# The fold of a quarter's rows and the copy of the rows, one slot later

### Which function is being tuned?

```
scores = einsum('bhqd,bhkd->bhqk', q, k) / sqrt(dk)
p_ = softmax(where(mask, scores, -1e32)) * mask          # causal
distcum = cumsum(p_)
dist = sqrt(clip((disttotal - distcum) * pos, 0))
total_effect = clip(exp(dist * gamma), 1e-5, 1e5)
scores = where(mask, scores * total_effect, -1e32)
p = softmax(scores)
out = einsum('bhqk,bhkd->bhqd', p, v)
```

### Which lines change?

`ROWS`, the delay of the fold, goes from 14 to 15, and `KEEP`, that of the row copy, from 15 to 16. The bank for the folded rows is now chosen against the last tile of the unit transposed in the new slot, and the transposes that wait for the row copy are those of the unit one later. The `ot` copy (`OUT`) stays at 14.

```diff
--- before.py
+++ after.py
@@ -50,7 +50,7 @@
 LOG, ROOT, EFFECT = 5, 8, 10
 SCORES2, WEIGH, SHIFT = 10, 11, 11
 SUM, EXP2 = 12, 13
-OUT, ROWS, KEEP = 14, 14, 15
+OUT, ROWS, KEEP = 14, 15, 16
 TINY = 1e-30
 FAR_OFF = 1e30
 CLEARED = NU + sum(n > 0 for n in PAD) + 1
@@ -89,7 +89,7 @@
 
 def rows_bank(q):
 
-    return (tiles_of((4 * q + 5) % NU)[-1] + 1) % 2
+    return (tiles_of((4 * q + 6) % NU)[-1] + 1) % 2
 
 
 def alone(eng, sem):
@@ -730,7 +730,7 @@
         def pe_transposes(pe, m, before, u):
 
             pe.wait_ge(sem("shifted"), m.n * NU + u + 1)
-            if u % 4 == 2 and (u > 2 or not first(m)):
+            if u % 4 == 3 and (u > 3 or not first(m)):
                 pe.wait_ge(sem("o"), m.n * NQ + u // 4)
             for k in tiles_of(u):
                 _, j0, n = TILES[k]
```

### What did one profiled run look like?

One profiled execution on the slowest core, in us unless ns is written; L12 is line 12 of the kernel. 1 busy time (PEld: TensorE's weight loads), 2 busy tenths in 40 slices (PEclk: granted clock), 3 DMA queues, 4 the chain that ended last, 5 costly groups with the idle time before them and its releaser, 6 DMA issues. The chain is left out here.

```text
span 3859.0 us, 85051 instructions
## 1 busy us (share of the span) xinstructions
PE 3387.7 (88%) x31424; PEld 1781.2 (46%) x31424; DVE 3427.8 (89%) x5924; ACT 3158.8 (82%) x4921; POOL 2672.9 (69%) x2616
## 2 busy tenths in 40 slices
PE   6888868889888889888889898988888988987898
PEld 2333324454445444444445444454445444554443
DVE  5677689999999999999999999999999999996676
ACT  1222259999999999999999999999999999997344
POOL 0111148888888888888888888888888888886000
PEclk9999979999999999999999999999999999999899
DMA  3222210000000000000000000000000000000121
GB/s 101 71 66 59 62 37 17 17 17 17 17 17 17 18 19 18 19 17 18 17 17 17 17 17 17 17 17 17 17 17 17 19 18 17 19 18 9 47 51 35
DMA packets 222299, 102.10 MB, mean 26 GB/s; under 512 B 174528, under 2 KB 191296, under 8 KB 221376
## 3 DMA queue, kind: packets, MB, share of 16 engines
q1 hardware_dynamic: 221888, 96.67, 10.3%
HBM read 66.22 MB, written 30.41 MB: 25 GB/s over the span
## 5 line engine op out<-in xcount | busy, mean ns | idle before, releaser
L875 POOL TENSOR_TENSOR xe<-xe,far 128x1024 f32<-128x1024 f32 (+15 forms) x1024 | 1321.6, 1291 | 321.3 <-DVE xe L850 302.7
L850 DVE TENSOR_TENSOR_SCAN xe<-wide,zero 128x1024 f32<-128x1024 f32 (+15 forms) x1024 | 1310.3, 1280 | 3.5 <-issue 0.2
L687 PE MATMUL wide<-ks,qs 96*64 96x512 bf16 (+7 forms) x6144 | 850.0, 338 | 317.2 <-DVE xe L850 138.0
L805 ACT ACTIVATE wide<-wide,negmax 128x1024 f32<-128x1024 f32 (+15 forms) x1024 | 769.4, 751 | 63.8 <-DVE negmax L841 58.2
L841 DVE TENSOR_REDUCE negmax<-wide 128x1 f32<-128x1024 f32 (+15 forms) x1024 | 735.7, 718 | 91.1 <-PE wide L689 86.7
L866 POOL TENSOR_SCALAR xe<-xe,max 128x1024 f32<-128x1024 f32 (+15 forms) x1024 | 737.3, 720 | 71.0 <-DVE max L822 70.6
L800 ACT ACTIVATE xe<-xe,rtot 128x1025 f32<-128x1025 f32 (+15 forms) x1024 | 753.4, 833 | 0.0
L822 DVE CUSTOM_DVE_ANT_0 xe<-xe,wide 128x1024 f32<-128x1024 f32 (+15 forms) x1024 | 725.2, 708 | 19.3 <-issue 4.0
L714 PE MATMUL bank<-pt,vals 128*18 128x128 f32 x9216 | 642.7, 284 | 0.2
L794 ACT ACTIVATE xe<-xe 128x1090 f32<-128x1090 f32 x512 | 604.9, 1181 | 0.0
L780 ACT ACTIVATE xe<-xe 128x1090 f32<-128x1090 f32 x512 | 600.6, 1173 | 0.0
(11 more groups left out here) (161 smaller groups left out, 3552.9 us busy)
## 6 DMA issues: line engine op xcount, KB each, us to landing
qs<-qk_parts SPq DMA_DIRECT2D x384, 48.0 KB
ks<-qk_parts SPq DMA_DIRECT2D x384, 48.0 KB
qk_parts<-part SPq DMA_DIRECT2D x96, 128.0 KB, 2.4
xe<-in_xT SPq DMA_DIRECT2D x32, 256.0 KB, 3.9
value_rows<-va SPq DMA_DIRECT2D x64, 72.0 KB, 1.7
vals<-value_rows SPq DMA_DIRECT2D x64, 72.0 KB, 1.8
attended_rows<-o SPq DMA_DIRECT2D x128, 36.0 KB
os<-attended_rows SPq DMA_DIRECT2D x32, 144.0 KB, 3.0
```

The lines of the kernel that those rows point to most:

```text
L687: pe.matmul(dst[g * R:(g + 1) * R, lo:hi], qs[m.p][g][:, q:q + R], ks[m.p][g][:, lo:hi], start=True, stop=hi < w)
L805: act.activation(s1[u % 2][:, 0:WIDTH[u]], s1[u % 2][:, 0:WIDTH[u]], ACT.Exp, bias=negmax[:, m.p, u:u + 1]).then_inc(sem("exp1"), 1)
L850: dve.tensor_tensor_scan(behind(m, u)[:, ::-1], s1[u % 2][:, 0:WIDTH[u]][:, ::-1], zero[:, 0:1].to_broadcast([P, WIDTH[u]]), 0.0, ALU.add, ...
L875: pool.tensor_tensor(span(m, u), span(m, u), far[:, m.s, T - WIDTH[u]:T], ALU.mult).then_inc(sem("far"), 1)
```

### How fast was the old version?

| | before |
|---|---|
| median of 3 runs | 3864.97 us (3864.83 to 3872.72) |
| the profiled execution | 3860.85 us, span 3859.0 us |
| TensorE (PE) busy | 3387.7 us, 88% |
| VectorE (DVE) busy | 3427.8 us, 89% |
| ScalarE (ACT) busy | 3158.8 us, 82% |
| GpSimd (POOL) busy | 2672.9 us, 69% |

### What happened to the run time?

New time over old: 1.0738, so slower.

| | before | after |
|---|---|---|
| median | 3865.67 us (3864.83 to 3872.72, 4 runs) | 4153.42 us (4140.68 to 4157.0, 4 runs) |
| profiled execution, span | 3859.0 us | 4150.9 us |
| ratio to before | | 1.0738, 95% interval 1.0717 to 1.0759 |

The account below looks back on a forecast made before the run. VectorE was taken to set the pace in the attention stage. A loss of 1.2 us a quarter (0.85 to 1.5) over 256 quarters, 305 us, gave 4170 us, range 4030 to 4290; slower by over 0.2% had 0.91.

Parts of the forecast that it names:

- The main cause: TensorE's order in the new slot: the fold stands between value products and wide first scores, delaying VectorE; 1.2 us a quarter.
- The fold's length: On TensorE between products and first scores in the new slot: the fold takes 1.07 us, from 1903.35 to 1904.42.
- The wait for ScalarE: Ahead of the moved fold: its new bank waits for ScalarE's exponential; loss up to 1.5 us a quarter, without it about 0.85.
- The row copy falls into the gap: On VectorE ahead of the delayed reduction: the row copy's 0.228 us is hidden in the wait, lowering the loss.
- Taking the fold from its old place gives nothing: Old slot, narrow first scores: the fold delays nothing there, so removing it gives VectorE only the row copy's 0.23 us.
- VectorE sets the pace: Attention stage: VectorE, busy 766.02 of 800 us, bounds the kernel and hardly ever waits for ScalarE, busy 772.60.
- The way to the other side: After first stalls TensorE and ScalarE run ahead, hiding the moved fold: 3845 us; little weight, faster by over 0.2% given 0.05.

### Why was the prediction right?

The forecast was 4170 us, range 4030 to 4290; 4153.42 us was measured.

- **The main cause**, as forecast: the fold of a quarter's rows, moved one slot later, stands in TensorE's order ahead of wide first scores that VectorE needs at once, and VectorE, which sets the pace, waits for it in every quarter (284.9 us ahead of the row copies against 3.8 us before, 256 times). With the fold put behind the first scores, in the same slot and with the same bank and wait, and the row copy behind the reduction, the kernel took 3934.91 us in place of 4153.42; part of this is a higher clock, and in stretches of 50 us at full clock VectorE was busy 47.42 us, against 44.64 in the changed kernel and 49.08 before, so 63% of the loss is gone at an equal clock. With the row copy alone behind the reduction it took 4474.44 us, and was slower at an equal clock too (VectorE busy 40.89 of 50 us against 42.30, at a clock of 0.90). So what must move is the fold on TensorE; moving the copy on VectorE alone does not help. The fold alone behind the scores was not measured.
- **The fold's length**, taken as 1.07 us a quarter: it takes 1.04 us in the new slot. That its length counts there is shown at an equal granted clock only: with one matmul in place of four it took 0.41 us, 0.63 us less, and the wait ahead of the row copy went from 0.98 to 0.38 us at full clock; VectorE was busy 46.98 of 50 us there, about half of the way from 44.64 in the changed kernel to 49.08 before. The time itself came down to 4089.6 us only, while TensorE's mean clock fell from 0.965 to 0.943. With the other three matmuls issued a slot earlier it was 4121.98 us at a clock of 0.927.
- **The wait for ScalarE** that the new bank brings was taken as up to 0.65 us a quarter (1.5 less 0.85). Put alone into the kernel before, it cost 56 us, 0.22 us a quarter. In the changed kernel TensorE waited for it ahead of the fold in 155 of the 256 quarters, 59.7 us in all, 0.23 us a quarter. This term was sized too high at its upper end: it had been read from one quarter in which ScalarE was late. The forecast took 1.2 us a quarter in all, between 0.85 and 1.5, and 1.12 us was measured; that it came so close is in part the choice of a point in that range.
- **The row copy falls into the gap** (0.23 us a quarter given back): right, and it counts for more than that. Behind the reduction it delayed the next transposes, and the time rose by 321 us, of which about 110 us is an estimate for this order at an equal clock, and the rest goes with a mean clock of 0.879.
- **Taking the fold from its old place gives nothing**: so it is. Made 0.63 us shorter there, it gave 30 us, 0.12 us a quarter, and in stretches of equal clock VectorE's busy time differs by 0.2% or less.
- **VectorE sets the pace**: ScalarE was busier in the stretch that was read (772.60 against 766.02 of 800 us), so busy time alone does not show it. The waits do: from 700 to 3500 us of the kernel before VectorE has no wait for ScalarE that the profile lists, and ScalarE waits 36.8 us for the reduction; after the change ScalarE waits 336.0 us for it in the whole span.
- **The way to the other side**, that TensorE and ScalarE run ahead and hide the fold, did not happen: every one of the 256 row copies waited. VectorE's waits for first scores fell, but by 17.5 us, probably because the copy had already waited.

Adding it up from measured terms: 1.04 us of fold and 0.22 us of wait, less 0.23 us of hidden copy, is 1.03 us a quarter, 264 us of the 288 us. The other 24 us are not assigned by a run. The low clock is a candidate: at 3056.47 us, at a clock of 0.50, one fold took 1.89 us, and the wait ahead of the row copies is 0.98 us on average at full clock and 1.11 us over all.

VectorE cannot step around the copy: the Trainium skill, "PSUM — Partial Sum Buffer", section "Engine vs sequencer instructions", states that VectorE's queue is strict first in, first out. The trace agrees: the exponentials that the scan of 320 columns reads were done at 1892.44 (ScalarE, L805), and still the scan started only at 1895.44, behind a copy that had waited 0.84 us and a reduction that had waited 0.22 us for TensorE.

### What carries over to other kernels?

In a software pipeline the cost of a small piece of work is set by what stands behind it in its engine's order: 1.04 us of fold cost nearly nothing ahead of narrow scores that nobody waited for, and about its full length (0.60 us less of wait for 0.63 us less of fold, at full clock) ahead of wide ones that the pacing engine took with no gap. Before moving a step, look in the timeline at the gap between the next result in its new slot and whoever takes it, and at which tile last held the buffer it will need. Where a waiting operation is the one charged with the loss, moving it may only uncover the next wait: the releaser is what has to move. And where a shortened or moved piece changes the granted clock, compare stretches of equal clock before judging by the time.

### What did the runs show of the hardware?

TensorE's granted clock was lower in some orders of the work than in others, and with it times moved by as much as by the edit under test. Mean clocks were 0.964 before, 0.965 after, 0.98 with the fold behind the scores, 0.943 with the short fold, 0.927 with the short fold and the rest of its matmuls a slot earlier, and 0.879 with the copy behind the reduction. Stretches of 1 us and of 5 us of the changed kernel show one fall (windows view: TensorE's busy time is the first of the five, the clock stands right behind them):

```profile
1498.00:1499.00 1.00, 0.00 (x1) 0.00 (x0) 1.00 (x2) 0.71 (x1) 0.19 (x1) 1.00 0.00 0
1499.00:1500.00 1.00, 0.25 (x4) 0.14 (x4) 0.94 (x5) 1.00 (x2) 0.54 (x1) 1.00 0.00 0
1500.00:1501.00 1.00, 0.91 (x9) 0.62 (x10) 1.00 (x4) 1.00 (x3) 1.00 (x2) 1.00 0.00 0
1501.00:1502.00 1.00, 1.00 (x12) 0.47 (x11) 1.00 (x1) 1.00 (x3) 0.92 (x2) 0.90 0.00 0
1502.00:1503.00 1.00, 1.00 (x8) 0.56 (x6) 1.00 (x2) 0.51 (x2) 0.76 (x2) 0.50 0.00 0
...
1505.00:1510.00 5.00, 4.98 (x36) 2.49 (x37) 3.87 (x8) 2.58 (x4) 2.41 (x4) 0.50 0.02 3
1510.00:1515.00 5.00, 4.47 (x42) 1.99 (x40) 3.97 (x8) 3.94 (x7) 3.70 (x4) 0.80 0.00 0
```

From 1505 to 1510 us the clock is at 0.50 throughout, 1.2 of 2.4 GHz. It fell between 1501 and 1502 us, while TensorE was busy, but TensorE had been busy only 0.25 of the 2 us from 1498 to 1500; it rose again between 1510 and 1515 us (0.80 on average there), with TensorE busy 4.98 of the 5 us before. The Trainium skill, "TensorE: Matmul & The Clock Gate", section "What's actually happening", states that the engine runs at one of these two levels only; the trace agrees so far as its lowest stretch shows 0.50 and the others between can be mixtures. Over the whole stage TensorE's busy time does not order the clocks: from 1500 to 2300 us it was busy 653.24 us in the changed kernel at a clock of 0.96, 685.93 us with the fold behind the scores at 0.99, and 696.13 us with the three matmuls a slot earlier at 0.92. A lower clock also makes the matmuls longer (1.89 us for a fold at 0.50, 1.04 us at full clock), so the busy time is partly its effect. What made the clock fall in one order and not in another was not tested and stays open.
